# One-hot expert rows written ahead of the weighing, and a unit table read without range checks

### Which function is being tuned?

```python
# layer 0: the likeliest expert
combine = mask * p[:, None]
def body(acc, ew):
    Wi_e, Wo_e, w_e = ew
    h = jax.nn.relu(x @ Wi_e) @ Wo_e
    return (acc + w_e[:, None] * h, None)
...
# layer 1: two groups of four, two experts of eight in each
w = ggate[:, :, None] * egate
flat = gidx[:, :, None] * E + eidx
comb = jnp.zeros((N, G * E), xf.dtype).at[jnp.arange(N)[:, None, None], flat].add(w)
...
h = jax.nn.gelu(jnp.einsum('nd,edm->nem', xf, W1) + b1, approximate=False)
y = jnp.einsum('nem,emd->ned', h, W2) + b2
out = jnp.einsum('ne,ned->nd', comb, y)
```

### What was edited?

The one-hot copies move out of `tagged` into a new function, `experts_of`, which also reads the experts' words; it is called ahead of `weigh`, and in layer 1 it waits for the `first` that last used the slot. `tagged` keeps the copy of the gate and place. All reads of the unit table pass a flag with which no range check is emitted for the register, on VectorE and SyncE alike, and so does the assertion in `select`.

```diff
@@ job_words
-                                                            min_val=0, max_val=most, bass_reorder=False)[1]
+                                                            min_val=0, max_val=most, bass_reorder=False,
+                                                            skip_runtime_bounds_check_because=BOUNDED)[1]
@@ select
-                        c = nc.s_assert_within(c, 0, NCHUNK)
+                        c = nc.s_assert_within(c, 0, NCHUNK, skip_runtime_bounds_check_because=BOUNDED)
@@
-                def tagged(j, i, s, again=True):
+                def experts_of(j, i, s, again=True):
+
+                    experts = job_words(mybir.EngineType.DVE, l, i, s, EXPERT, 2, E[l] - 1)
+                    if l:
+                        if again:
+                            dve.wait_ge(s_hp[l], j * 2 - 2)
+                        for u, e in enumerate(experts):
+                            ins = dve.tensor_copy(xgT[CP:128, s, 1, UNIT * u:UNIT * u + UNIT],
+                                                  view(table[CP:128, bass.ds(e + (WHERE["ident"][0] + CP), 1)], [[0, UNIT]]))
+                        ins.then_inc(s_expert, 1)
+                    return experts
+
+                def tagged(j, i, s, experts, again=True):
 
                     dve.wait_ge(s_gat[l][s], i * 16 + 16)
                     if again:
                         dve.wait_ge(s_yw[l], j - 1)
-                    for u, e in enumerate(job_words(mybir.EngineType.DVE, l, i, s, EXPERT, 2, E[l] - 1)):
+                    for u, e in enumerate(experts):
                         mine = slice(UNIT * u, UNIT * u + UNIT)
-                        if l:
-                            ins = dve.tensor_copy(xgT[CP:128, s, 1, mine], view(table[CP:128, bass.ds(e + (WHERE["ident"][0] + CP), 1)], [[0, UNIT]]))
                         dve.tensor_copy(hold[mine, s, :], xg[l][s][mine, bass.ds(e * 2 + D, 2)])
-                    if l:
-                        ins.then_inc(s_expert, 1)
@@ the loop of VectorE
                 with dve.Fori(0, more) as r:
+                    experts = experts_of(r * 2 + 3, r + 1, 1)
                     weigh(r * 2 + 1, r, 1, True)
-                    tagged(r * 2 + 3, r + 1, 1)
+                    tagged(r * 2 + 3, r + 1, 1, experts)
                     slots_of(r * 2 + 5, 1)
                     select(r + 3, 0)
+                    experts = experts_of(r * 2 + 4, r + 2, 0)
                     weigh(r * 2 + 2, r + 1, 0, True)
-                    tagged(r * 2 + 4, r + 2, 0)
+                    tagged(r * 2 + 4, r + 2, 0, experts)
                     slots_of(r * 2 + 6, 0)
                     select(r + 3, 1)
```

More of the change, by code:

```diff
@@ L63 @@
 NCHUNK = TOK // UNIT
+BOUNDED = "list_jobs sums one-hot rows and takes the minimum, so each word of the table is in its range"
 FEWEST_ROUNDS = tuple(-(-c * TOK // UNIT // 4) for c in (1, 4))
@@ L1094, in experts @@
                     ins.then_inc(s_hbo, 1)
-                tagged(0, 0, 0, False)
+                tagged(0, 0, 0, experts_of(0, 0, 0, False), False)
                 slots_of(2, 0)
-                tagged(1, 0, 1, False)
+                tagged(1, 0, 1, experts_of(1, 0, 1, False), False)
                 slots_of(3, 1)
                 select(2, 0)
+                experts = experts_of(2, 1, 0)
                 weigh(0, 0, 0, False)
-                tagged(2, 1, 0)
+                tagged(2, 1, 0, experts)
                 slots_of(4, 0)
@@ L1104, in experts @@
                 with dve.Fori(0, more) as r:
+                    experts = experts_of(r * 2 + 3, r + 1, 1)
                     weigh(r * 2 + 1, r, 1, True)
-                    tagged(r * 2 + 3, r + 1, 1)
+                    tagged(r * 2 + 3, r + 1, 1, experts)
                     slots_of(r * 2 + 5, 1)
                     select(r + 3, 0)
+                    experts = experts_of(r * 2 + 4, r + 2, 0)
                     weigh(r * 2 + 2, r + 1, 0, True)
-                    tagged(r * 2 + 4, r + 2, 0)
+                    tagged(r * 2 + 4, r + 2, 0, experts)
                     slots_of(r * 2 + 6, 0)
                     select(r + 3, 1)
+                experts = experts_of(more * 2 + 3, more + 1, 1)
                 weigh(more * 2 + 1, more, 1, True)
-                tagged(more * 2 + 3, more + 1, 1)
+                tagged(more * 2 + 3, more + 1, 1, experts)
                 weigh(more * 2 + 2, more + 1, 0, True)
```

### What does the profiler show before the change?

The page is one execution under the profiler, slowest core; times in us unless marked ns, Lnnn a source line. Parts: engine busy times, 40 slices in busy tenths (PEclk is TensorE's granted clock), DMA queues, the critical chain, the costliest instruction groups (busy, mean ns, idle before and its releaser), DMA issues.

```text
span 538.9 us, 9826 instructions
## 1 busy us (share of the span) xinstructions
PE 400.1 (74%) x2844; PEld 258.1 (48%) x2844; DVE 195.2 (36%) x616; ACT 133.5 (25%) x299; POOL 105.9 (20%) x122
## 2 busy tenths in 40 slices
PE   6890886269998996997548787878787877878750
PEld 6660553126663743564215454545454545555430
DVE  2335276313323166457532323232223233232303
ACT  1250312013441251242103222222222222222210
POOL 4203000112320181000212222221212122222210
PEclk9996597569999796579759888899888889798895
DMA  8542001592952184001387335553537735565416
GB/s 271 133 103 47 0 0 41 158 265 72 264 136 67 43 254 75 1 2 38 98 219 189 92 90 157 149 150 99 165 101 185 220 116 150 155 162 143 131 48 143
DMA packets 63605, 66.42 MB, mean 123 GB/s; under 512 B 14586, under 2 KB 52737, under 8 KB 63580
## 3 DMA queue, kind: packets, MB, share of 16 engines
q1 hardware_dynamic: 57292, 55.40, 39.6%
q0 software_dynamic: 3552, 6.98, 4.5%
q10 hardware_dynamic: 2736, 3.73, 2.4%
HBM read 101.12 MB, written 8.37 MB: 203 GB/s over the span
## 4 chain that ended last, share of the span: by engine, by line
PE 56%; DMA 11%; DVE 10%; issue 9%; SPq 6%; DVEq 5%; ACT 1%; POOLq 0%
PE ps L1149 48%; DVEq L339 4%; PE ps L1396 3%; DMA early<-parts 2%; DMA vload<-values 2%; DMA kblk<-in_L_ffn_wi 2%; PE ps L1255 2%; PE ps L1376 1%; PE ps L1290 1%; DMA reltab<-early 1%; DVE yw L1078 1%; DMA decaytab<-powers 1%; DMA parts<-yw,into 1%; PE ps L1182 1%; DMA xg<-rows,idx 1%
## 5 line engine op out<-in xcount | busy, mean ns | idle before, releaser
L1149 PE MATMUL ps<-kblk,xgT 96*64 96x384 f32 (+1 forms) x576 | 129.0, 600 | 55.6 <-DVE xgT L1067 25.3
L1149 PEld LDWEIGHTS ps<-kblk,xgT 96*64 96x64 f32 (+1 forms) x576 | 48.8, 159 | 107.4 <-issue 102.1
L1149 PEld LDWEIGHTS ps<-w,hid 128*64 128x64 f32 x864 | 70.0, 144 | 21.5 <-issue 17.3
L1149 PE MATMUL ps<-w,hid 128*64 128x192 f32 x864 | 79.7, 334 | 0.7 <-ACT hid L726 0.7
L721 ACT ACTIVATE act_rows<-ps 128x384 f32<-128x384 f32 x72 | 35.4, 491 | 150.6 <-PE ps L1149 150.6
L559 POOL DMA_INDIRECT parts<-yw,into x36 | 36.4, 1011 | 172.1 <-DVE yw L1078 172.1
L1050 DVE TENSOR_TENSOR sel<-pos,table 128x320 bf16 x80 | 35.8, 489 | 79.7 <-issue 79.7
L552 POOL DMA_INDIRECT xg<-rows,idx x38 | 37.1, 976 | 92.7 <-DVE idx L1057 90.3
L1149 PE MATMUL ps<-zero_bf 128*128 128x512 bf16 x167 | 40.4, 396 | 0.0
L1077 DVE CAST into<-hold 128x1 uint32<-128x1 f32 x36 | 5.5, 154 | 89.9 <-PE ps L1149 89.7
L715 ACT ACTIVATE xgT<-ps 96x256 f32<-96x256 f32 x36 | 13.7, 382 | 89.3 <-PE ps L1376 89.2
(11 more groups left out here) (181 smaller groups left out, 418.7 us busy)
## 6 DMA issues: line engine op xcount, KB each, us to landing
kblk<-in_L_ffn_W SPq DMA_DIRECT2D x56, 576.0 KB
w<-in_L_ffn_W SPq DMA_DIRECT2D x56, 576.0 KB
kblk<-in_L_ffn_wi SPq DMA_DIRECT2D x16, 576.0 KB
w<-in_L_ffn_wo SPq DMA_DIRECT2D x16, 576.0 KB
vload<-values SPq DMA_DIRECT2D x6, 432.0 KB
reltab<-early ACTq DMA_DIRECT2D x5, 426.0 KB, 5.2
early<-in_patchesT SPq DMA_DIRECT2D x6, 288.0 KB, 3.7
rel<-reltab SPq DMA_DIRECT2D x16, 60.8 KB
```

Of the source, the lines that this page charges most:

```text
L1149: return pe.matmul(o, a, b, start=start, stop=stop, skip_group_check=True)
```

### What were the times without the change?

| what | value |
| --- | --- |
| median of 3 runs | 539.13 us (534.45 to 541.19) |
| the profiled execution | 540.72 us, span 538.9 us |
| TensorE matmuls busy | 400.1 us, 74% of the span |
| VectorE / ScalarE / GpSimd busy | 195.2 / 133.5 / 105.9 us |
| chain that ended last | PE 56%, DMA 11%, DVE 10%, issue 9%, DVE's sequencer 5% |
| one-hot copies (L1067) | 56, two in each of 28 jobs of layer 1 |
| granted TensorE clock, mean | 0.84 |
| DMA moved, mean | 123 GB/s |

### What happened to the run time?

The edit saved 12.6% of the run time.

The kernel after takes 471.97 us (median of 4 runs, 466.37 to 474.04) against 537.73 us before (median of 4 runs): a ratio of 0.874, 95% interval 0.864 to 0.885. The ratio leaves out the run of 474.04 us, which fell in a slower state of the chip. The forecast was 478 us. The profiled execution took 472.21 us with a span of 470.4 us, 68.5 us less than before.

The account below looks back on a forecast made before the run. The prediction took TensorE, the busiest engine, as held up by waits for VectorE's copies in layer 1's expert loop. Savings of 46, 24 and 3 us make 73 us, so 466 us; 12 us come back: 478 us, between 465 and 500 us.

Parts of the forecast that it names:

- The wait, forecast at 46 us: Layer 1 expert loop: TensorE's idle before nearly every job, 48.4 us, shrinks to 0.1 us in each of 25 jobs.
- The clock, forecast at 24 us: Layer 1 expert loop: without idle, 14 jobs' 40 matmuls take 4.77 instead of 6.46 us, saving 24 us.
- Checks at the start of each layer, forecast at 3 us: Where each layer begins: fewer range checks save an estimated 3 us.
- What comes back from the weight loads, forecast at 12 us: Layer 1 expert loop: jobs in which two experts begin wait for weights, perhaps at low clock; 12 us lost, an estimate.
- The forecast's strongest rival: Layer 1: weights or gathered rows land just before VectorE's copies; only 3 us go, 536 us; chance of within 2% 0.04.

### Why was the prediction right, and which of its terms were mis-sized?

**The main cause.** In layer 1 TensorE waited 1.94 us before the first product of nearly every job, 48.4 us in 25 jobs, for one-hot copies that VectorE made only after it had weighed the last output. With the copies ahead of the weighing that wait is gone, and the clock falls no more, but for one stop. With the order alone changed and every range check kept, the kernel took 473.09 us against 542.89 us before, a ratio of 0.871; the whole change has 0.874.

**The wait, forecast at 46 us.** This held. The forecast took 5.80 us as the time of a job, from layer 0, which has no one-hot, and left 0.1 us of idle in each. The jobs are 5.80 us apart but for one stop, and the 0.1 us was not needed. It also took the stretches put down to "issue" for the same wait as those put down to VectorE, and they went together.

**The clock, forecast at 24 us.** The forecast was that without idle stretches all jobs take their short time, and this was shown by itself. Dummy matmuls in the idle stretches of the kernel before, with every wait kept, took 25 us off (518.03 against 542.89 us). In 14 of 25 jobs the 40 matmuls had taken 6.46 us, and now none did. The granted clock of such a stretch of the kernel before (457.70 to 467.20 us) was 0.82, an average over the two levels of 1.2 and 2.4 GHz; that of a job with 4.77 us was 1.00. The page "TensorE: Matmul & The Clock Gate" of the Trainium skill, section "A second HAM failure mode: psum-queue depth-cycling", describes a kernel in which short idle times between groups of matmuls make the clock swing between its two levels; the traces here agree, 6.46 us and 4.77 us for the same 40 matmuls.

**Checks at the start of each layer, forecast at 3 us.** This term was too large: 1.1 us came in layer 1 and 0.1 us in layer 0. In layer 1 the first product starts 11.2 us after the unit table is written, where it was 16.3 us before. The next job's first product, however, starts at 21.7 instead of 23.1 us, since it now waits 4.13 us for its weights. In layer 0 the first product starts 9.9 instead of 11.7 us after the table, the next one waits 5.23 instead of 4.36 us for its weights, and from the table to the last weighing it is 67.5 us where it was 67.6 us. The saving met loads that had been hidden behind it.

**What comes back from the weight loads, forecast at 12 us.** This term was mis-sized by half: in 25 jobs there was one stop, which cost 6.1 us with its low clock. The forecast scaled the traffic of the busiest stretch, 0.76 of the DMA engines' time at 196 GB/s, by 1.49 to 1.13 of what they have, and expected stops in all jobs in which two experts begin. The jobs of that stretch (400 to 430 us in the kernel before) run in the kernel after in 364 to 390 us. There the DMA engines were 0.95 busy at 235 GB/s, in 370 to 390 us 1.00, and there the one stop lies. So the scaled share was a fair sign for these jobs, but for them alone: in other stretches of 30 us in the loop of the kernel before the share was 0.45 to 0.58, which scales to 0.86 at most, and none of the jobs there stopped. With the later loads left out the experts' stage was 6.6 us shorter (182.3 against 188.9 us). In another execution of the kernel after only 3.6 us were left to gain (185.9 us): TensorE waited 0.5, 2.1 and 0.9 us for weights there, and the clock did not fall.

**What the prediction did not price.** It named the register reads and the checks ahead of the copies as part of the wait, but gave the checks no figure of their own. Left out alone, with the copies still behind the weighing, they take 44 us off (498.89 against 542.89 us): 0.8 us of the 1.94 us of each wait, 20 us, and again the whole 24 us of the clock, for with 1.1 us of idle it never fell. So the two halves of the change do not add up. Of the stage from the unit table of layer 1 to the last weighing the order alone takes 71 to 72 us, the checks alone 44 us, and both together 69 and 72 us in two executions. Each brings back the same clock, and the order puts the checks off the path, but for about 0.15 us in some ten jobs.

Nor did it price the attention of layer 1, which the change does not touch. In a second comparison three of six executions of the kernel after took 457.35 to 460.59 us, below the forecast's range of 465 to 500 us. In the profiled one of them that attention ran at a granted clock of 0.96 instead of 0.61, which put the unit table 8.9 us earlier. That the first comparison fell inside the range is in part luck, for there the attention ran at the lower clock in the profiles of both kernels (0.61 and 0.62). Two errors of the sum offset each other besides: the start of the layers gave 2 us less than forecast and the wait 2 us more. The 6 us too many for the weight loads are about what lies between 478 and 471.97 us.

**The sum.** Before, the 14 slow jobs were 9.49 us apart and the 11 others 7.81 us; now all are 5.80 us apart but for the stop. 14 x 3.69 + 11 x 2.01 = 73.8 us. Less 6.1 us for the stop, and with 1.1 us from the start of the layer, this is 68.8 us; measured in that stage were 68.8 us.

**The other side.** The forecast's strongest rival was that weights or gathered rows land only just before the copies, so that the gaps stay under another name. It did not come about: in the loop one job waited 0.32 and 2.73 us for its two weights, and none waited for gathered rows.

### What carries over to other kernels?

When an engine of little load writes something that the busiest one needs, look at what stands ahead of it in its own program: here two copies of 0.2 us each, needed and ready to be made, cost 1.94 us a job because they stood behind a wait for an output. If two parts of a change shorten the same wait, measure each alone before adding them up, and count the clock with the idle time, since either part may bring all of it back. And when traffic is scaled to a faster kernel, scale every stretch and not only the busiest: here one stretch passed what the DMA engines have and brought one stop of 6 us, where 12 us had been forecast.

### What did the runs show of the hardware?

The clock followed idle stretches that are short beside a job. With 1.94 us of idle in each job of 7.8 us or more the granted clock fell in 14 of 25 jobs; with 1.13 us of idle, or with 1.05 us left beside dummy matmuls, it fell in none (1.00 from 300 to 460 us and from 300 to 480 us). With no idle at all it stayed at 1.00 for 63 us on end (300 to 363 us in the kernel after). After a single stop of 2.73 us it was 0.50 (1.2 GHz) for the next 6 us; in another execution of the same kernel it stayed at 1.00 after stops of 2.1 and 0.9 us.

Range checks are not free where a short program waits for them. Each is a register operation of 190 ns and an assertion of 23 ns on VectorE's sequencer, 150 and 18 ns on SyncE's, and with them VectorE idles 1.8 to 2.3 us between writing `idx` and writing `sel` (in `select`) instead of 1.0 us.

The attention of layer 1 (210 to 245 us) ran at a granted clock of 0.61 or 0.96 in two executions of the kernel after, and of 0.52 or 0.98 in two of the order alone; the stage behind it began 9 and 17 us earlier at the higher clock. No run here shows what decides it.
